# Laying out the first v beside the last products, moving ScalarE's scaling behind a SiLU, and spreading the experts' norm over more slots

**Profile.** How to read it: one execution, slowest core, us unless ns; L and a number is a source line. 1 busy time by engine, 2 the same in 40 slices (tenths; PEclk the granted TensorE clock), 3 DMA queues, 4 the chain that set the end, 5 groups by cost and what they waited for, 6 DMA issues and landing times. The chain is left out here.

```text
span 4071.7 us, 79074 instructions
## 1 busy us (share of the span) xinstructions
PE 3061.0 (75%) x21582; PEld 2016.1 (50%) x21582; DVE 3283.0 (81%) x7151; ACT 2591.4 (64%) x6555; POOL 2998.3 (74%) x3494
## 2 busy tenths in 40 slices
PE   6699974777777777777777487877777777887777
PEld 3466654666666666666666243333333333433333
DVE  4477764888888888888889588888888888888888
ACT  2366655777777777777777466656555556666665
POOL 1243344888888888888888787778787777777778
PEclk8899996555555555555555689999899999999999
DMA  3477666555555555555553421323122121323110
GB/s 148 121 228 234 200 187 157 147 149 146 149 147 148 147 150 147 149 146 148 147 150 100 170 102 61 117 67 117 60 97 82 63 102 64 117 69 115 61 40 34
DMA packets 710342, 507.44 MB, mean 125 GB/s; under 512 B 374869, under 2 KB 671925, under 8 KB 704694
## 3 DMA queue, kind: packets, MB, share of 16 engines
q1 hardware_dynamic: 709814, 501.50, 41.0%
HBM read 312.17 MB, written 188.77 MB: 123 GB/s over the span
## 5 line engine op out<-in xcount | busy, mean ns | idle before, releaser
L1467 ACT ACTIVATE part<-pair,gate 128x128 f32<-128x128 f32 x2304 | 656.9, 370 | 624.7 <-PE pair L1366 501.4
L960 PE MATMUL pair<-t_w,v_t 55*96 55x96 f32 x8192 | 851.6, 389 | 164.1 <-ACT sv L1010 130.4
L960 PEld LDWEIGHTS pair<-t_w,v_t 55*96 55x96 f32 x8192 | 754.6, 268 | 256.8 <-ACT sv L1010 160.2
L908 POOL TENSOR_TENSOR rstd<-var,mhalf 96x8 f32<-96x8 f32 x384 | 765.4, 1993 | 39.6 <-DVE var L1084 23.8
L1018 ACT ACTIVATE y_t<-y_t,rstd 96x128 f32<-96x128 f32 x1536 | 505.2, 405 | 358.5 <-POOL rstd L908 358.4
L1661 DVE SCALAR_TENSOR_TENSOR acc<-pair,gate,acc 128x128 f32<-128x128 f32 x1728 | 606.2, 351 | 61.6
L1072 DVE TENSOR_TENSOR y_t<-sv,y_t 96x768 f32<-96x768 f32 x512 | 486.9, 968 | 179.8 <-ACT sv L1010 166.7
L969 PE MATMUL bank<-ident,y_t 96*128 96x96 f32 x1536 | 351.0, 382 | 333.2 <-POOL y_t L917 316.1
L1529 POOL TENSOR_TENSOR part<-part 128x256 f32<-128x256 f32 x576 | 431.7, 749 | 193.4 <-ACT part L1467 190.1
L917 POOL TENSOR_TENSOR y_t<-y_t 96x512 f32<-96x512 f32 x384 | 398.3, 1037 | 189.5 <-ACT y_t L1018 99.7
L1366 PE MATMUL pair<-ew_hi,tok_hi 128*128 128x512 f16 x1152 | 458.9, 398 | 104.7 <-DVE acc L1661 103.8
(11 more groups left out here) (232 smaller groups left out, 6311.0 us busy)
## 6 DMA issues: line engine op xcount, KB each, us to landing
v_s<-v_tokens SPq DMA_DIRECT2D x768, 96.0 KB
u_s<-u_tokens SPq DMA_DIRECT2D x384, 192.0 KB, 2.6
xc<-in_x SPq DMA_DIRECT2D x32, 1152.0 KB, 6.5
v_tokens<-o_v SPq DMA_DIRECT2D x192, 192.0 KB, 2.5
u_tokens<-o_u SPq DMA_DIRECT2D x192, 192.0 KB, 2.6
z_cols<-zt SPq DMA_DIRECT2D x192, 192.0 KB, 2.7
z_rows<-zt SPq DMA_DIRECT2D x192, 192.0 KB, 2.7
zc<-z_cols SPq DMA_DIRECT2D x8, 4608.0 KB, 13.6
```

What stands on the lines that cost most here:

```text
L908: nc.gpsimd.tensor_tensor(rstd[0:LINE, n % 3, :, :], var[0:LINE, n % 3, :, :], mhalf[0:LINE, 0:1].unsqueeze(2).to_broadcast([LINE, CH, 2]) ...
L960: mm = nc.tensor.matmul(out[:, :, c, :], v_t[VR * r:VR * r + VK, k % 2, o, :, c], t_w[VR * r:VR * r + VK, o * CB + c, :].rearrange("p (m d ...
L1467: last = nc.scalar.activation(part[:, s % PR, e, :], pair[1][:, s % 2, e * C:(e + 1) * C], ACT.Copy, scale=gate[:, p, s, 4 + e:5 + e])
```

**Old kernel.**

- time, median of 3 runs: 4078.71 us (4073.13 to 4078.71)
- the profiled execution: 4073.54 us, span 4071.7 us
- granted clock of TensorE, mean: 0.758

**Computes.**

```python
B, C, H, W = 8, 128, 96, 96            # x: [B, C, H, W] float32
def mixer(s):                          # s: a sequence [N, C], N = H * W
    u, v = split(s @ W_in.T + b_in)
    u = silu(u)
    v = silu(depthwise_conv1d(v, taps=7, pad=3) + dw_b)
    y = layernorm(u * v) * gamma + beta
    return y @ W_out.T + b_out
# the mixer runs along rows and columns, forwards and backwards; the four are averaged
x = x + 0.25 * (m_lr + m_tb + m_rl + m_bt)(layernorm_over_C(x))
t = tokens(x)                          # [B, N, C]
n = layernorm(t)
p = softmax(n @ router_w + router_b);  top_p, top_i = top_k(p, 2);  top_p /= sum(top_p)
expert_out = einsum('bnd,edc->bnec', n, expert_w) + expert_b      # all 8 experts
t = t + sum_k top_p[k] * expert_out[top_i[k]]
```

**Change tried.**

- Projection to mixer: the buffers of v and u of the mixer now live beside the projection's, in memory that also holds the third image buffer and the taps' raw rows at other times. From tile 144 of 192 on, the first v's 24 chunks are loaded and laid out by POOL, one in every second tile. Three chunks of u are loaded ahead too. The transfers of the taps are spread over the first 98 stores. In the last products, when the banks of the mean are no longer used, tiles go in turn to two pairs of PSUM banks instead of one.
- Mixer: from step 4 on, ACT scales the lines of the step before after the first of the step's two convolutions, not ahead of both.
- Experts: the 12 chunks of the next block's norm start at slots -7, -6, -4, ... 11 of the block (18 slots apart, reaching back into the block before) instead of 0 to 11; the gates start one slot earlier, at slot 30, and work on a copy of the logits that ACT makes. The subtraction that makes the low part of z goes from DVE to POOL. ACT's gated experts (4 to 7), their matmuls and POOL's two sums go one tile ahead of DVE's; DVE starts its sum of four from POOL's sum, so that POOL's third addition and the buffer acc go.

```diff
+            t_w = inner.enter_context(nc.sbuf_tensor("t_w", [128, C // 2, 2 * HL], F32))
+            shared = inner.enter_context(nc.sbuf_tensor("shared", [128, VT_SIZE + VS_SIZE + US_SIZE], F32))
+            v_t = shared[:, 0:VT_SIZE].rearrange("p (a o l c) -> p a o l c", a=2, o=NQH, l=LINE)
+            v_s = shared[:, VT_SIZE:VT_SIZE + VS_SIZE].rearrange("p (b l c) -> p b l c", b=VB, l=VL)
+            u_s = shared[:, VT_SIZE + VS_SIZE:VT_SIZE + VS_SIZE + US_SIZE].rearrange("p (b l c) -> p b l c", b=US, l=CH)
+            x_last = shared[:, 0:N]
+            t_raw = shared[:, N:N + 2 * HL * C // 2].rearrange("p (m n) -> p m n", n=C // 2)
+            s_vs = [inner.enter_context(nc.semaphore(f"v_chunk_loaded_{k}")) for k in range(VB)]
+            s_us = [inner.enter_context(nc.semaphore(f"u_chunk_loaded_{k}")) for k in range(US)]
...
+def lay_out_v(nc, g, k, ch):
+    return nc.gpsimd.tensor_copy(g["v_t"][0:VR + VK, k % 2, :, ch * VL:(ch + 1) * VL, :],
+                                 g["v_s"][0:VR + VK, ch % VB, :, :].rearrange("p j (g c) -> p g j c", c=CB))
...
-        ULAG = LAG + 2
+        ULAG = LAG + 3
+        LATE = G + 3 - ULAG
+
+        def product_banks(t):
+            return (bank[0], bank[1]) if t >= LATE and t % 2 else (v_bank, u_bank)
         b_uv = g["b_in"].rearrange("(s c) -> s c", s=2)
...
+                    if t < 2 * (HL + 1):
+                        tap_row(*divmod(t, HL + 1))
+                    if t == MIX_STEP:
+                        sp.wait_ge(s_pad, 32 * B)
+                        sp.wait_ge(s_one, 1)
+                        for k in range(OR):
+                            sp.wait_ge(s_out[k], 32 * NTB // OR)
+                    if t >= MIX_STEP and (t - MIX_STEP) % 2 == 0 and t < MIX_STEP + 4 * VCH:
+                        load_v(sp, g, *divmod((t - MIX_STEP) // 2, VCH))
+                for n in range(US):
+                    load_u(sp, g, 0, n)
                 for k in range(OR):
                     sp.wait_ge(s_out[k], 32 * ((G - 1 - k) // OR + 1))
...
+                    if t == TAP_STEP + 8:
+                        pool.wait_ge(s_tw, 8)
+                        nc.gpsimd.memset(v_s[:, :, :, :], 1.0).then_inc(s_one, 1)
+                    if t >= MIX_STEP + V_WAIT and (t - MIX_STEP) % 2 == 0:
+                        k, ch = divmod((t - MIX_STEP - V_WAIT) // 2, VCH)
+                        pool.wait_ge(s_vs[ch % VB], v_loaded(0, k, ch))
+                        lay_out_v(nc, g, k, ch).then_inc(s_vc, 1)
                 pool.wait_ge(s_tw, 8)
+                for ch in range(VCH - V_WAIT // 2, VCH):
+                    k = 1
+                    pool.wait_ge(s_vs[ch % VB], v_loaded(0, k, ch))
+                    lay_out_v(nc, g, k, ch).then_inc(s_vc, 1)
+                pool.wait_ge(s_vc, 2 * VCH)
...
+                        free = t - 1 if t > LATE else t
+                        pe.wait_ge(s_u, free)
+                        pe.wait_ge(s_v, free)
                     else:
...
-TAP_STEP = 30
+TAP_STEP = 110
+MIX_STEP, V_WAIT = 144, 6
...
+                for n in range(US, HCH):
+                    load_next_u(0, n)
+                load_v(sp, g, 2, 0)
                 for n in range(HCH):
-                    load_v(0, n)
-                    load_u(0, n)
...
-                nc.gpsimd.memset(v_s[:, :, :, :], 1.0).then_inc(s_one, 1)
-                for k in range(2):
-                    for ch in range(VCH):
-                        pool.wait_ge(s_vs[ch % VB], v_loaded(0, k, ch))
-                        v_out(k, ch)
...
-                        if s >= 1:
-                            scale(at, k, s - 1)
-                        elif not first:
-                            scale(at.then(-1), k - 1, HCH - 1)
+                        if s < FIRST:
+                            if s >= 1:
+                                scale(at, k, s - 1)
+                            elif not first:
+                                scale(at.then(-1), k - 1, HCH - 1)
                         for o in groups_of(s):
                             if ahead >= 1:
                                 conv_out(at.then(1), o)
                             if o % 2 == 0:
+                                scale(at, k, s - 1)
                                 z_out(at, s - ZOUT)
                         if s < ZOUT and not first:
...
+        FIRST_SLOT = LN_FIRST + ZS
         VCOPY, VTURN, VCHAIN, RTURN, RSPLIT, SPREAD0 = KC + 2, KC + 3, KC + 3, KC + 5, KC + 6, KC + 7
         TURN, RESULT = 5, 6
-        GATE0 = BT - 5
+        GATE0 = BT - 6
+
+        def norm_slot(n):
+            return LN_FIRST + n * (KC - 1 - LN_FIRST) // (KC - 1)
+
+        def chunks(s, stage):
+            return [n for n in range(KC) if norm_slot(n) + stage == s]
 
         def spread_slot(n):
             return SPREAD0 + 3 * n // 4
 
-        assert spread_slot(KC - 1) + 3 < GATE0
+        assert spread_slot(KC - 1) + 3 <= GATE0
+        assert BT + norm_slot(0) > spread_slot(KC - 1) and BT + norm_slot(0) + VA > GATE0
 
         def tb(n):
             return slice(n * TB, (n + 1) * TB)
...
+                def expert(at, p, t, half, free, done):
+                    after(pe, free, at(BT, t - 1))
                     ts = slice(t * 128, (t + 1) * 128)
-                    for half, (free, done) in enumerate(((s_acc, s_ea), (s_part, s_eb))):
-                        after(pe, free, at(BT, t - 1))
-                        o = pair[half][:, t % 2, :]
-                        es = slice(half * 4, half * 4 + 4)
-                        for k, (a, b) in enumerate(((tok_hi, ew_hi), (tok_hi, ew_lo), (tok_lo, ew_hi))):
-                            mm = nc.tensor.matmul(o, a[:, p, ts], b[:, es, :].rearrange("p e c -> p (e c)"),
-                                                  start=(k == 0), stop=(k == 2))
-                        mm.then_inc(done, 1)
+                    es = slice(half * 4, half * 4 + 4)
+                    for k, (a, b) in enumerate(((tok_hi, ew_hi), (tok_hi, ew_lo), (tok_lo, ew_hi))):
+                        mm = nc.tensor.matmul(pair[half][:, t % 2, :], a[:, p, ts], b[:, es, :].rearrange("p e c -> p (e c)"),
+                                              start=(k == 0), stop=(k == 2))
+                    mm.then_inc(done, 1)
 
...
+                        if s < BT - 1:
+                            expert(at, p, s + 1, 1, s_part, s_eb)
+                        elif ahead >= 1:
+                            expert(at.then(1), (k + 1) % 2, 0, 1, s_part, s_eb)
+                        expert(at, p, s, 0, s_fin, s_ea)
                         if s == 3 * (KC - 1) + TURN - BT and not (isinstance(i, int) and i == 0 and k == 0):
                             turn(at.then(-1), KC - 1)
                         if s >= TURN and (s - TURN) % TPC == 0:
                             turn(at, (s - TURN) // TPC)
                         if ahead >= 1:
                             norm_steps(at.then(1), (k + 1) % 2, s)
-
-                for s in range(0, BT):
+                        if ahead >= 2:
...
+                def logits_out(at):
+                    act.wait_ge(s_lg, at(KC, KC))
+                    after(act, s_gate, at(1))
+                    nc.scalar.activation(logits[:, :, :].rearrange("p t e -> p (t e)"), bank[2][:, 0:BT * E], ACT.Copy
+                                         ).then_inc(s_lc, 1)
...
+                def gated(at, p, t):
+                    if t == 0:
+                        act.wait_ge(s_gate, at(1, 1))
+                    act.wait_ge(s_eb, at(BT, t + 1))
+                    after(act, s_fin, at(BT, t + 1 - PR))
+                    for e in range(4):
+                        last = nc.scalar.activation(part[:, t % PR, e, :], pair[1][:, t % 2, e * C:(e + 1) * C], ACT.Copy,
+                                                    scale=gate[:, p, t, 4 + e:5 + e])
+                    last.then_inc(s_part, 1)
...
+                def z_low(at, n):
+                    pool.wait_ge(s_zh, at(KC, n + 1))
+                    nc.gpsimd.tensor_tensor(z_lo[:, n % ZR, :], zr[:, n, :], z_hi[:, n % ZR, :], ALU.subtract
+                                            ).then_inc(s_zl, 1)
...
+                def part_sum(at, t):
+                    pool.wait_ge(s_part, at(BT, t + 1))
+                    p = part[:, t % PR, :, :]
+                    nc.gpsimd.tensor_tensor(p[:, 0:2, :], p[:, 0:2, :], p[:, 2:4, :], ALU.add).then_inc(s_pl, 1)
+                    pool.wait_ge(s_pl, at(BT, t + 1))
+                    nc.gpsimd.tensor_tensor(p[:, 0, :], p[:, 0, :], p[:, 1, :], ALU.add).then_inc(s_sum, 1)
...
-                        nc.gpsimd.tensor_tensor(fin[:, s % FR, :], p[:, 0, :], acc[:, s % PR, :], ALU.add).then_inc(s_fin, 1)
...
                     dve.wait_ge(s_ea, at(BT, t + 1))
-                    after(dve, s_fin, at(BT, t + 1 - PR))
-                    a = acc[:, t % PR, :]
```

(152 more changed lines are left out.)

116 lines of the change are left out of this document (51 added, 65 removed).

**Predicted.** No engine was taken as full: in-order queues wait on each other in turn, mostly in the experts. Experts 150, projection to mixer 20 and mixer 30 sum to 200 us, from 4078.7 to 3880 us, 3790 to 3985 in 8 of 10.

**Effect.** New time over old: 0.9826, so faster.

| | before | after |
|---|---|---|
| time, median | 4077.13 us (4073.13 to 4078.71) | 4005.57 us (3998.57 to 4009.31) |
| ratio, 95% interval | | 0.9826 (0.9811 to 0.9842) |
| span of the profiled run | 4071.7 us | 3996.8 us |
| granted clock of TensorE, mean | 0.758 | 0.750 |

What follows compares the result with a forecast made beforehand.

Steps and rivals of the forecast that it cites:

- The term for the experts, 150 us: Experts' stage: a third to a half of the gap in tile time closes, about 10 us a block, 150 us over 15 blocks.
- Slower tiles as the strongest rival: Experts: tiles keep 3.06 us, seven gate slots each take 1 us longer; 105 us lost against 50 won, 4135 us; slower 0.06.
- The term for the mixer, 30 us: Mixer: convolutions stand behind ACT's wait for rstd; 1 us of each half's 49 goes, 30 us in all.
- The term for the way from projection to mixer, 20 us: Projection to mixer: PE's 33.7 us wait for v's layout goes, u's chunks still take about 15 us; net 20 us.

**Why the forecast of 3880 us was wrong: one term of three fell, and one was missing.**

The kernel took 4005.6 us, 72 less than before; 199 less were forecast, with 3985 as the upper bound.

**The main cause of what was measured.** Two reorderings made the gain. With the 98 transfers of the taps put back ahead of the projection's first store, the kernel took 4034.6 us, 34 more by its ratio to the kernel before on the same chip. With ACT's scaling in the mixer put back ahead of both convolutions it took 4041.1 us, 37 more by the ratios. Each was put back alone, and they sum to 71 of the 72 us. What is left nearly cancels in the traces: 9.1 us won between the projection's fourth tile and the mixer's first statistics, 2.7 lost in the experts' stage. The experts part, the largest of the change, is worth nothing: with the old experts' stage behind the new projection and mixer the kernel took 3995.0 us (ratio 0.9811, with 0.9826 for the full change, and intervals that overlap).

**The term for the experts, 150 us, failed.** The step was: no engine is full at 3.06 us a tile, VectorE is the fullest with 2.55, so take work from it, put ACT ahead, even out TensorE's work, and a third to a half of the gap closes, 10 us a block. Blocks went from 110.2 to 108.6 us. The runs show three things in its place.

- VectorE's load was no price. With z's low part put back on VectorE, 9 us more work for it in each block, the kernel became 46 us faster by the ratios, not slower, and its blocks took 107.7 us. Before the change VectorE was busy 83% of this stage, the most of all engines, and yet taking work from it bought nothing.
- Spreading the norm moved time between slots. Slots 0 to 11, where TensorE was busy 35.7 of 38.4 us, fell by 8.2 us on average; slots 28 to 35, into which five chunks' projections went, took back 3.2 and those between 3.4. Against the same kernel with the norm back over 12 slots, the spread won 8.3 us in slots 0 to 11 and lost 7.6 in slots 28 to 35 and 1.8 between. Those last slots were not the spare time that their idle engines suggested. VectorE works out the gates there, and each chunk is a round trip: TensorE's projection, VectorE's residual sum x, TensorE's centring. x stood behind 2 to 3 us of gate steps, the centring matmul waited for x for up to 4.4 us, and the experts' matmuls waited behind it. With x ahead of the gates, and nothing else changed, the kernel took 3968.1 us, 34 less by the ratios. That shows the price of the order, not of the wait alone: TensorE's waits for x summed to 71.1 us after 73.2 in 1100 us, while its busy time fell at a higher mean clock (below). With the norm back over 12 slots the kernel took 3972.6 us, and slots 28 to 35 fell from 33.6 to 26.0 us. They had been 30.4 before the change: what ACT's half ahead and the rest had won there, 4.4 us a block, the spread used up and more. How much is ACT's half ahead alone was not tried. The Trainium skill says on the page PSUM — Partial Sum Buffer, in the section Engine vs sequencer instructions, that the queues of ScalarE, VectorE and GpSimdE are strict first-in first-out and that matmuls start and complete in program order. This case's trace agrees: TensorE stood idle for 2.53 us ahead of a centring matmul, with the next tile's matmuls behind it.
- The start of the stage was left out of the sum and cost 34.7 us (81.1 to 115.8 from the mixer's last transpose to ACT's first tile). 16.5 of them went away when z's low part was back on VectorE: on POOL, the first block's twelfth one stood behind two memsets of 7.77 us. 14.7 went away with the norm over 12 slots: five of the next block's chunks had moved their projections into the first block's own norm (17 projections ahead of the first gated tile instead of 12), with nothing to hide them. Each was taken back alone, never both; if they add up, 3.5 us are left, and those are not settled.
- The clock had no place in the sum. Over blocks 1 to 13 TensorE ran the same 6006 matmuls in 1119.5 us of busy time at a mean granted clock of 0.94 before, and in 1153.2 us at 0.92 after the change, 2.6 us more a block (the clock goes between 2.4 and 1.2 GHz, and these are means). With x ahead of the gates it was 1124.9 us at 0.94. No run tells how much of a block's time this cost; with the norm over 12 slots the blocks were 1.1 us shorter than the changed kernel's at the same 0.92.

**Slower tiles as the strongest rival.** The forecast's way to a slower kernel, 6 in 100, was that the tiles keep 3.06 us and the slots with gates each take 1 us longer for the chunks moved there. The kernel did not become slower, but that cost was real: slots 28 to 35 took 33.6 us where the same kernel with the norm over 12 slots took 26.0, 0.95 us a slot. The rival missed that slots 0 to 11 would win 8.2 us a block, which paid for it.

**The term for the mixer, 30 us, held.** Its step was that convolutions stand behind ACT's wait for rstd, the factor of the norm that GpSimd works out. The change took 35.1 us off by the traces and 37 by the run with the old order. The wait for rstd is as long as before, 284.3 and 293.9 us in 1300 us, but TensorE's wait for ACT to take a convolution fell from 108.9 to 16.2 us. The size of the term, 1 us of each half's 49, came from no row, so that it came so near was in part luck.

**The term for the way from projection to mixer, 20 us, was about right for its step and mis-sized as a term.** It held that v's layout, for which TensorE stood 33.7 us, goes and that u's chunks still take some 15. From the last tile to the mixer's first statistics it took 58.4 and then 43.5 us, 14.9 less. The tiles from 3 to the last took 5.8 us longer: v's loads lifted the mean busy share of the DMA engines to 0.9 from 500 to 580 us (0.56 to 0.69 before), and from 500 to 590 us tile evictions waited for the store of u, 31.7 us on VectorE and 18.9 on ScalarE. The whole way gained 9.1 us. The last 35 tiles took 73.3 us after 68.9, so four accumulators gave no gain that this left visible; they were not tried alone.

**The term that was missing: the taps, 33 us.** The forecast knew that the taps' transfers were spread over the stores and gave it no price. The trace of the kernel before shows it: TensorE was busy 10.7 of the 43.7 us from 110 to 153.7 us, and the fourth tile's eviction waited 34.8 us for the first tile's store, which stood behind the taps.

**What to carry to other kernels.**

Where several in-order engines wait on each other and none is full (here 60 to 83% busy), shares of busy time price nothing: cut the block by its slots and ask in each which engine is full, and move work only out of a slot whose engine is full and into one where the round trips are free too. Within a slot, an instruction that another engine waits for goes ahead of a burst that nobody waits for yet. Price the first pass of a software pipeline by itself, since what is hidden in the steady blocks stands bare there, and look at one-off set-up work (transfers ahead of the first store, memsets) with the same care as at loops. And compare TensorE's busy time and granted clock for the same matmuls: a reordering can change them, as here.

**What the runs showed of the hardware that was not expected.**

- A memset of 32 partitions by 9216 float16 elements on POOL took 7.77 us, longer than eight subtractions of 127 by 384 elements (7.03 us).
- 48 small transfers from one queue took 35.12 us to issue, 0.73 us each, and everything behind them on it waited: the first tile's store began at 149.92 us.
- The same subtraction took 771 ns on DVE and 933 ns on POOL; the kernel that had it on DVE, the busier engine, was the faster one by 46 us.
- The same matmuls of 13 blocks kept TensorE busy for 1119.5 us at a mean granted clock of 0.94, and for 1153.2 us at 0.92 after the change.
